# A decoder layer on one core: normalisation operands and sums moved to PSUM, and the passage from the recurrence to the attention rebuilt

## The chip, the cores and the metric

One core of one Trainium2 chip runs the whole program. The metric is the device time of one execution in microseconds.

## The reference

A post-norm decoder layer on `x` (32 sequences of 112 tokens, width 256) and a context (32 x 375 tokens, width 128), all fp32:

```python
v, q, lg = split(x @ W_in.T); q = silu(q); k = 1 - sigmoid(lg); g = log_sigmoid(lg)
# per head (2 heads of 128): S_t = exp(g_t) * S_{t-1} + k_t v_t^T ; o_t = q_t S_t
o = layernorm(o * sigmoid(x @ W_g1.T @ W_g2.T)) * ln_w ; x = layernorm(x + o @ W_out.T)
x = layernorm(x + softmax((x@Wq+bq) (ctx@Wk+bk)^T / 4) (ctx@Wv+bv) @ Wo + bo)   # 16 heads of 16
h = gelu(x @ W1.T + scale * x @ m1.T + b1)          # m1, m2: outer products of 16 tokens of x
x = layernorm(x + h @ W2.T + scale * h @ m2.T + b2)
```

## The kernel before

Three phases follow one another, each a block with a program per engine; barriers stand between them. Engines wait for one another through counting semaphores. `after(eng, sem, value)` waits when the value is positive, `there(g, N)` says whether group `g` exists, and `steps` writes out the first and last steps and loops over the rest.

**Recurrence** (`gla_phase`). 16 groups of two sequences (`GROUPS`), 224 tokens each. Every engine runs the same `step(g)`, in which groups at several stages meet: for `f = g + 2` TensorE projects `lg` and `q` into `lg_bank` and `q_bank`, VectorE clips them (`pre`), ACT turns them into logarithms and sigmoids (`ex`, `lp`, `sg`), VectorE takes a running sum (`cum`, the scan on line 664) and differences of it (`dist`), ACT exponentials of these (`dec`), POOL the products `kh` and `qh`. For `n = g + 1` come `v` and the gate. For `g` TensorE multiplies five levels of scores, VectorE copies the valid parts of each (`masked`, line 639) and TensorE multiplies by `v` into `o_bank`. For `g - 1` and `g - 2` VectorE forms `og` and `r1`, their statistics, and `on` (line 586) and `x1` (line 593), which TensorE transposes. `lp` is `ex` under another name. POOL also splits `x` into two parts (`cut_x`) and keeps `x1` plus a bias in `xres`.

**Attention** (`attention_phase`). 32 batches `b`, each of 12 slots. Keys and queries are projected ahead of use, split in three bf16 parts by POOL (`kp`, `qp`), stored by SP's queue to DRAM (`k_parts`, `q_parts`) and loaded in stacked rows (`KS`, `QS`, four buffers each, `load_stack`). From a stack TensorE computes scores whose row maxima VectorE takes (`nm`, line 1132, batch `b + 1` and `b + 2` ahead); their transpose `mT` goes by DMA into one row of `QS` (`shift_row`), against a row of `ones` in `KS`. Then come scores, exponentials (`PT`) and the product with `V`. All DMAs of the kernel are issued by SP in program order.

**The passage.** Some of the attention's first work is done in the recurrence's last steps, by the functions `early_sync`, `early_tensor`, `early_vector`, `early_scalar` and `early_pool`, called at the end of steps 14, 15 and 16: weights and context splits on VectorE (14 and 15), key and query projections of the first groups (15 and 16), the first values (16). At the attention's start buffers are cleared: VectorE clears `QS01`, `KS01`, `ones` and a bank, copies the identity and fills the mask columns of `V`; POOL clears `QS1x` and `KS1x`. Then step `p = -1` prepares the first maxima.

**Feed-forward** (`ffn_phase`). 8 groups of 448 tokens; per group TensorE makes eight tiles `h`, ACT the gelu, VectorE the high part `hT[0]`, POOL the low part (line 1562), TensorE the output. Extra low-rank terms go through `spread`, `tm`, `tmp`, `odd1` and `evens`. The input of the next group is split by VectorE (`xp` cast) and POOL (line 1566), ACT copies `odd1` from it, and TensorE's product with it comes half way through the output.

Of the kernel before, what the change touches and what calls it, by code (L numbers as in the profile page):

```python
# [5 lines left out]
F32 = mybir.dt.float32  # L6
# [11 lines left out]
SC, C = 375, 128  # L18
# [211 lines left out]
def early_tensor(pe, g, m):  # L230
# [14 lines left out]
    if g == 15:  # L245
# [3 lines left out]
        keys(0, 1, b)  # L249
        pe.wait_ge(s["k_sb"], 1)  # L250
# [19 lines left out]
def early_vector(dve, g, m):  # L270
# [9 lines left out]
    if g == 14:  # L280
# [47 lines left out]
def early_pool(pool, g, m, gla):  # L328
# [35 lines left out]
def gla_phase(nc, m, ctx, io):  # L364
# [20 lines left out]
    lp = ex  # L385
# [18 lines left out]
    rstd = sb("rstd", [S, 2, 2])  # L404
# [9 lines left out]
    a_bank = [a0, a1]  # L414
    N = GROUPS
# [5 lines left out]
    with nc.Block() as block:  # L421
# [30 lines left out]
        def _(pe):  # L452
            pe.wait_ge(s["w_in_low"], 1)

            def step(g, half, k):
                n, nk = g + 1, 1 - k
                if there(g + 2, N):

                    pe.wait_ge(s["x_low"], g + 3)
                    after(pe, s["pre_lg"], g + 2)  # L460
# [57 lines left out]
                for l in range(LEVELS):  # L518
# [4 lines left out]
                    if there(g, N):  # L523
# [5 lines left out]
                        mm.then_inc(s["a_ps"], 1)  # L529
                if isinstance(g, int) and g == 1:  # L530
# [10 lines left out]
                if there(g, N):  # L541
# [3 lines left out]
                    after(pe, s["og_done"], g)  # L545
# [11 lines left out]
        def _(dve):  # L557
# [9 lines left out]
            def step(g, half, k):  # L567
# [12 lines left out]
                def normalise():  # L580

                    if there(g - 1, N):
                        dve.wait_ge(s["rstd_done"], g)
                        after(dve, s["onT_ps"], g - 1)
                        for b in range(2):
                            ts = dve.tensor_scalar(on[:, b, :], og[:, b, :], mv[:, 0, b, 0:1], rstd[:, 0, b:b + 1], ALU.subtract, ALU.mult)
                        ts.then_inc(s["on_done"], 1)
                    if there(g - 2, N):
# [3 lines left out]
                        for b in range(2):  # L592
                            ts = dve.tensor_scalar(x1[k][:, b, :], r1[:, b, :], mv[:, 1, b, 0:1], rstd[:, 1, b:b + 1], ALU.subtract, ALU.mult)
# [23 lines left out]
                if there(g - 1, N) or there(g - 2, N):  # L617
# [5 lines left out]
                    bn.then_inc(s["mv_done"], 1)  # L623
                if there(f, N):
# [33 lines left out]
                if there(f, N):  # L658
# [3 lines left out]
                    dve.wait_ge(s["l_done"], f + 1)  # L662
# [1024 lines left out]
```

## Time and profile before

| | us |
|---|---|
| median of 3 runs | 1019.66 (1017.63 to 1021.75) |
| profiled execution | 1018.53 |
| its span | 1016.7 |
| TensorE, VectorE busy | 887.1, 827.1 |
| ACT, POOL busy | 578.2, 595.7 |
| mean granted clock | 0.957 |

The busy time is a mean over three phases, so the rows further down take it stretch by stretch. The granted clock is that of TensorE, as a share of its upper level.

### The profile page before, as it was taken

To read this page: it belongs to the slowest core of one execution; us is meant where nothing else is said; L and a number is where in the kernel's file an instruction comes from. 1 tells how busy PE (TensorE), PEld (TensorE's weight loads), DVE (VectorE), ACT (ScalarE), POOL (GpSimd) and SP (SyncE) were. 2 spreads that over 40 slices of the span, in tenths; PEclk is the share of its full clock that TensorE was granted. 3 is DMA by queue.
4 is the path that set the end of the run, shared out by engine and by line. 5 is a ranking of instruction groups with operands and counts; after the bars stand their busy time and mean duration, and the time that the engine had idled before them with its cause. 6 is when DMAs were issued, how large, how long until landed. Compare 5 with 4: busy or idle time off the path is not lost. (4 is left out here: it accounts for less than half of the span.)

```text
span 1016.7 us, 28110 instructions
## 1 busy us (share of the span) xinstructions
PE 887.1 (87%) x9208; PEld 738.7 (73%) x9208; DVE 827.1 (81%) x1622; ACT 578.2 (57%) x1204; POOL 595.7 (59%) x665
## 2 busy tenths in 40 slices
PE   3688988988673899999999999999855999999996
PEld 2587888888562677777777777777634788888985
DVE  3689999999847778888888888888836788888884
ACT  0676666666331577878888888877642223323331
POOL 3878878877668656666666666666012444444332
PEclk9799999999985999999999999999985999999999
DMA  4101101100234877777777777777303000000001
GB/s 140 37 11 36 37 21 33 36 18 18 55 74 117 191 178 183 192 194 189 190 192 192 193 191 187 189 185 183 89 4 105 3 22 6 23 23 23 23 19 36
DMA packets 84279, 97.54 MB, mean 96 GB/s; under 512 B 33091, under 2 KB 77317, under 8 KB 81029
## 3 DMA queue, kind: packets, MB, share of 16 engines
q1 hardware_dynamic: 84212, 96.69, 37.6%
q8 instruction: 37, 0.61, 0.2%
q14 instruction: 30, 0.24, 0.1%
HBM read 68.63 MB, written 27.87 MB: 95 GB/s over the span
## 5 line engine op out<-in xcount | busy, mean ns | idle before, releaser
L1132 DVE TENSOR_REDUCE nm<-bank 112x1 bf16<-112x375 f32 (+1 forms) x352 | 244.7, 720 | 47.5 <-PE bank L1032 46.6
L1166 ACT ACTIVATE PT<-bank 128x448 f32<-128x448 f32 x384 | 205.0, 546 | 63.8 <-PE bank L1045 57.7
L1032 PE MATMUL bank<-KS,QS 126*112 126x375 bf16 x512 | 145.2, 336 | 8.2 <-DMA QS<-q_parts 4.4
L1045 PE MATMUL bank<-QS,KS 127*128 127x112 bf16 x1536 | 139.8, 214 | 2.8 <-ACT PT L1166 2.3
L1562 POOL TENSOR_TENSOR hT<-h,hT 128x448 fp32r<-128x448 f32 x64 | 79.2, 1272 | 103.7 <-DVE hT L125 103.7
L1045 PEld LDWEIGHTS bank<-QS,KS 127*128 127x128 bf16 x1536 | 95.8, 98 | 37.5 <-ACT PT L1166 10.3
L527 PE MATMUL bank<-qh,kh 128*112 128x112 f32 x640 | 78.4, 272 | 31.5 <-DVE aT L639 31.5
L125 POOL CAST kp<-kf 128x375 bf16<-128x375 f32 x64 | 31.9, 499 | 118.7 <-DMA k_parts<-kp 55.1
L132 PEld LDWEIGHTS bank<-w,hT 128*112 128x112 f32 x768 | 92.2, 175 | 12.2 <-issue 6.0
L1010 PE MATMUL bank<-PT,V 128*17 128x112 f32 (+1 forms) x3072 | 99.6, 262 | 0.1
L132 PE MATMUL bank<-w,hT 128*112 128x256 f32 x768 | 96.9, 282 | 3.1 <-POOL hT L1562 2.9
L527 PEld LDWEIGHTS bank<-qh,kh 128*112 128x112 f32 x640 | 71.6, 184 | 38.3 <-DVE aT L639 37.1
L1527 ACT ACTIVATE h<-bank,b 128x448 f32<-128x448 f32 x64 | 40.8, 637 | 100.2 <-PE bank L1397 97.7
L132 PE MATMUL bank<-xp,w 128*128 128x448 f32 x384 | 92.7, 377 | 1.7 <-DVE w L1488 1.7
L794 POOL TENSOR_TENSOR kh<-kk,dec 128x256 f32<-128x256 f32 (+1 forms) x64 | 58.4, 913 | 51.1 <-ACT dec L747 51.1
L1010 PEld LDWEIGHTS bank<-PT,V 128*17 128x17 f32 (+1 forms) x3072 | 67.6, 103 | 25.9 <-ACT PT L1166 11.8
L132 PEld LDWEIGHTS bank<-xp,w 128*128 128x128 f32 x384 | 74.3, 195 | 9.7 <-DVE w L1488 2.4
L132 PE MATMUL bank<-wvp,ctxp 128*128 128x256 f32 x288 | 61.3, 322 | 11.2 <-issue 9.7
L132 PE MATMUL bank<-xp,w_inp 128*128 128x224 f32 x384 | 54.0, 303 | 18.9 <-POOL xp L764 18.9
L125 DVE CAST hT<-h 128x448 fp32r<-128x448 f32 x64 | 70.3, 1169 | 0.0
L1032 PEld LDWEIGHTS bank<-KS,QS 126*112 126x112 bf16 x512 | 54.7, 131 | 18.0 <-DVE nm L1132 7.2
L132 PEld LDWEIGHTS bank<-xp,w_inp 128*128 128x128 f32 x384 | 51.3, 218 | 20.2 <-POOL xp L764 10.5
(182 smaller groups left out, 1998.9 us busy)
## 6 DMA issues: line engine op xcount, KB each, us to landing
k_parts<-kp SPq DMA_DIRECT2D x32, 562.5 KB, 5.1
KS<-k_parts SPq DMA_DIRECT2D x32, 562.5 KB, 5.4
KS<-k_parts SPq DMA_DIRECT2D x32, 375.0 KB, 6.0
ctxr<-in_ctxT SPq DMA_DIRECT2D x32, 187.5 KB, 3.1
KS<-k_parts SPq DMA_DIRECT2D x32, 187.5 KB, 6.2
q_parts<-qp SPq DMA_DIRECT2D x16, 336.0 KB, 3.6
QS<-q_parts SPq DMA_DIRECT2D x32, 168.0 KB, 5.8
xT<-in_xT SPq DMA_DIRECT2D x16, 224.0 KB, 2.8
```

The costliest lines, as they stand in the source:

```text
L125: return eng.tensor_copy(out, a)
L132: mm = pe.matmul(out, a[x], b[y], start=start and i == 0, stop=stop and i == 2)
L527: mm = pe.matmul(a_bank[(k * LEVELS + l) % 2][0:S, j * S:(j + 1) * S], kh[k][:, l, j, :], qh[k][:, l, j, :], start=True, stop=True)
L794: pool.tensor_tensor(blocks(kh[k][:, l], run), blocks(kk, run), blocks(dec[:, l], run), ALU.mult)
L1010: mm = pe.matmul(pv_bank[32 * i:32 * i + v.shape[1], u * S:(u + 1) * S], v, PT[(j * SLOTS + slot) % RING][:, i * S:(i + 1) * S], start=(c ...
L1032: mm = pe.matmul(mx_bank[bank_of(g, h - first)][0:S, 0:SC], QS[kk][jj][0:SHIFT_ROW, h, :], KS[kk][jj][0:SHIFT_ROW, h, :], start=True, stop ...
L1045: mm = pe.matmul(st_bank[slot % 2][:, i * S:(i + 1) * S], KS[k][j][:, u * 4 + i, CHUNK[c]:CHUNK[c] + 128], QS[k][j][:, u * 4 + i, :], star ...
L1132: dve.tensor_reduce(nm[:, first:first + n], src, AX.X, ALU.max, negate=True).then_inc(s["max_done"], 1)
L1166: act.activation(PT[(j * SLOTS + slot) % RING][:, :], st_bank[slot % 2][:, 0:W], ACT.Exp).then_inc(s["pt_done"], 1)
L1527: act.activation(h[:, t, :], h_bank[t % len(h_bank)][:, 0:FT], ACT.Gelu, bias=b1[:, t:t + 1]).then_inc(s["gelu_done"], 1)
L1562: pool.tensor_tensor(hT[1][:, t, :], h[:, t, :], hT[0][:, t, :], ALU.subtract).then_inc(s["h_low"], 1)
```

## The change

In the recurrence `rstd` moves to PSUM (the first columns of `o_bank`), and the normalisation reads it as a second tensor, broadcast along the row. The logarithm for `lg` is written back to `lg_bank` and the scan reads it there; ACT's joint logarithm and exponential are split in two each, and the exponential for `lg` is taken later, behind the copy of `x1T`. TensorE waits for other semaphores accordingly. In the passage, the calls of the early functions move and take names, clearing is done on 32-bit views, and the setup of the attention is shared by VectorE, ACT and POOL; SP's queue gets another order. In the feed-forward phase two pieces of VectorE's work move. The core of the diff:

```diff
+def heads(a):
+
+    return a[:, :].rearrange("p (h n) -> p h n", h=NH)
...
+KEYS, WEIGHTS, CONTEXT, VALUES = "keys", "weights", "context", "values"
...
-    if g == 15:
+    if g == KEYS:
         pe.wait_ge(s["w_low"], 2)
         pe.wait_ge(s["ctx_low"], 1)
         keys(0, 0, a)
         keys(0, 1, b)
+    if g == 15:
...
-    if g == 14:
+    if g == WEIGHTS:
...
-    if g == 15:
+    if g == CONTEXT:
...
-        pool.memset(t["QS00"][:, :, :], 0.0)
-        pool.memset(t["KS00"][:, :, :], 0.0).then_inc(s["cleared"], 1)
+        pool.memset(t["QS00"][:, :, :].bitcast(F32), 0.0)
+        pool.memset(m.flat00[:, :].bitcast(F32), 0.0).then_inc(s["cleared"], 1)
...
+    rstd = o_bank[0:S, 0:4].rearrange("p (i b) -> p i b", i=2)
...
-                    after(pe, s["pre_lg"], g + 2)
+                    after(pe, s["cum_done"], g + 2)
+                    after(pe, s["f_done"], (g + 2) * 2)
...
+                    if l == 3 and isinstance(g, int) and g == 15:
+                        early_tensor(pe, KEYS, m)
...
-                    after(pe, s["og_done"], g)
+                    after(pe, s["on_done"], g)
+                    after(pe, s["x1_done"], g - 1)
...
-                            ts = dve.tensor_scalar(on[:, b, :], og[:, b, :], mv[:, 0, b, 0:1], rstd[:, 0, b:b + 1], ALU.subtract, ALU.mult)
+                            ts = dve.scalar_tensor_tensor(on[:, b, :], og[:, b, :], mv[:, 0, b, 0:1], rstd[:, 0, b:b + 1].to_broadcast([S, E]), ALU.subtract, ALU.mult)
...
-                            ts = dve.tensor_scalar(x1[k][:, b, :], r1[:, b, :], mv[:, 1, b, 0:1], rstd[:, 1, b:b + 1], ALU.subtract, ALU.mult)
+                            ts = dve.scalar_tensor_tensor(x1[k][:, b, :], r1[:, b, :], mv[:, 1, b, 0:1], rstd[:, 1, b:b + 1].to_broadcast([S, E]), ALU.subtract, ALU.mult)
...
+                if isinstance(g, int) and g == 16:
+                    early_vector(dve, CONTEXT, m)
...
-                    dve.tensor_tensor_scan(cum[:, :, :].rearrange("p g s -> p (g s)"), keep[:, :], lp[:, 0, :], 0.0, ALU.mult, ALU.add).then_inc(s["cum_done"], 1)
+                    dve.tensor_tensor_scan(cum[:, :, :].rearrange("p g s -> p (g s)"), keep[:, :], lg_bank[:, 0:W], 0.0, ALU.mult, ALU.add).then_inc(s["cum_done"], 1)
                 masked(1)
+                if isinstance(g, int) and g == 15:
+                    early_vector(dve, WEIGHTS, m)
...
+                if isinstance(g, int) and g == 17:
+                    early_scalar(act, VALUES, m)
...
-                    act.activation(lp[:, :, :], ex[:, :, :], ACT.Ln, bias=m.one[:, :]).then_inc(s["l_done"], 1)
-                    act.wait_ge(s["l_done"], f + 1)
+                    act.activation(lg_bank[:, 0:W], ex[:, 0, :], ACT.Ln, bias=m.one[:, :]).then_inc(s["l_done"], 1)
+                    act.activation(ex[:, 1, :], ex[:, 1, :], ACT.Ln, bias=m.one[:, :]).then_inc(s["l_done"], 1)
+                    act.wait_ge(s["l_done"], f * 2 + 2)
                     after(act, s["k_done"], f)
                     after(act, s["q_done"], f)
-                    act.activation(sg[:, :, :], lp[:, :, :], ACT.Exp, scale=-1.0).then_inc(s["f_done"], 1)
+                    act.activation(sg[:, 1, :], ex[:, 1, :], ACT.Exp, scale=-1.0).then_inc(s["f_done"], 1)
...
+                if isinstance(g, int) and g == 15:
+                    early_scalar(act, KEYS, m)
...
+                    act.wait_ge(s["cum_done"], f + 1)
+                    act.activation(sg[:, 0, :], lg_bank[:, 0:W], ACT.Exp, scale=-1.0).then_inc(s["f_done"], 1)
+                    act.wait_ge(s["f_done"], f * 2 + 2)
...
-            sp.dma_start(wo[:, :, :], io["Wo_units"]).then_inc(s["w_here"], 16)
-            sp.dma_start(upper[:, :], io["c_upper"]).then_inc(s["w_here"], 16)
-            sp.wait_ge(s["ones_done"], 2)
-            sp.dma_start(KS[0][0][SHIFT_ROW:SHIFT_ROW + 1, :, :], ones[:, :]).then_inc(s["ones_in"], 16)
-            sp.dma_start(KS[0][1][SHIFT_ROW:SHIFT_ROW + 1, :, :], ones[:, :]).then_inc(s["ones_in"], 16)
...
+                    if second:
+                        shift_row(b + 1, 1 - j, nk)
+                        store_queries(p)
...
+                    if first:
+                        sp.wait_ge(s["ones_done"], 1)
+                        sp.dma_start(KS[0][0][SHIFT_ROW:SHIFT_ROW + 1, :, :], ones[:, :]).then_inc(s["ones_in"], 16)
+                        sp.wait_ge(s["cleared"], 2)
+                        sp.dma_start(KS[0][1][SHIFT_ROW:SHIFT_ROW + 1, :, :], ones[:, :]).then_inc(s["ones_in"], 16)
+                        sp.wait_ge(s["ones_done"], 2)
+                        load_stack(b + 3, p + 1 + j, 1 - j, nk)
+                        sp.dma_start(wo[:, :, :], io["Wo_units"]).then_inc(s["w_here"], 16)
+                        sp.dma_start(upper[:, :], io["c_upper"]).then_inc(s["w_here"], 16)
...
+                    if first:
+                        sp.wait_ge(s["cleared"], 3)
+                        sp.wait_ge(s["ones_done"], 3)
...
-            pe.wait_ge(s["w_here"], NW)
...
-            dve.memset(QS[0][1][:, :, :], 0.0)
-            dve.memset(KS[0][1][:, :, :], 0.0).then_inc(s["ones_done"], 1)
             dve.memset(ones[:, :], 1.0).then_inc(s["ones_done"], 1)
+            dve.memset(QS[0][1][:, :, :].bitcast(F32), 0.0).then_inc(s["ones_done"], 1)
             dve.memset(pv_bank[:, :], 0.0)
-            dve.tensor_copy(idb[:, :], m.ident[:, :])
-            for k in range(2):
-                for j in range(2):
-                    for c in range(CHUNKS):
-                        dve.tensor_copy(V[k][:, j, c, 0:NH * VW + 1:VW], vmask[:, c:c + 1].to_broadcast([128, NH + 1]))
+            for j in range(2):
+                ms = dve.memset(QS[1][j][:, :, :].bitcast(F32), 0.0)
+            ms.then_inc(s["ones_done"], 1)
...
+            act.activation(idb[:, :], m.ident[:, :], ACT.Copy)
+            a = vmask[:, 0:CHUNKS]
+            src = bass.AP(tensor=a.tensor, offset=a.offset, ap=[list(a.ap[0]), [0, 2], [1, CHUNKS], [0, NH + 1]])
+            for k in range(2):
+                act.activation(V[k][:, :, :, 0:NH * VW + 1:VW], src, ACT.Copy)
...
+            pool.memset(flat[0][1][:, :].bitcast(F32), 0.0).then_inc(s["cleared"], 1)
             for j in range(2):
-                pool.memset(QS[1][j][:, :, :], 0.0)
-                ms = pool.memset(KS[1][j][:, :, :], 0.0)
+                ms = pool.memset(flat[1][j][:, :].bitcast(F32), 0.0)
...
+            def spread_rows(g):
+
+                dve.wait_ge(s["even2_in"], (g + 1) * LR * 16)
+                for r in range(LR):
...
+                    tt = dve.tensor_tensor(spread[rows, :, :], src, own_rows[rows, :, :], ALU.mult)
+                tt.then_inc(s["spread_done"], 1)
...
+                        if y == 0 and there(g, N):
+                            spread_rows(g)
...
+                if there(g + 1, N):
+
+                    after(dve, s["h_ps"], (g + 1) * TILES)
+                    after(dve, s["odd2_done"], g + 1)
+                    high(dve, x[0][:, :, :], m.x1T[:, :, bass.ds((g + 1) * FT, FT)]).then_inc(s["xh_done"], 1)
```

VectorE, from the end of step 14 of the recurrence to step 15 (`wk`, `wv` are the attention's weights, `p0` and `p1` their high and low parts, `ctxr` a raw context, `mv` the statistics). Before:

```order
L639 COPY_PREDICATED aT0<-masks,bank 112x448 [waits g_a_ps,g_a_masked]
L282 MEMSET ctxr 128x1 [waits a_w_here]
L283 TENSOR_SCALAR bqs<-bq 128x2
L125 CAST wkp0<-wk 128x256
L125 CAST wvp0<-wv 128x256
L288 TENSOR_TENSOR wkp1<-wk,wkp0 128x256 [waits a_w_high]
L288 TENSOR_TENSOR wvp1<-wv,wvp0 128x256
L125 CAST ctxp00<-ctxr 128x376 [waits a_ctx_in,a_ctx_clear]
L278 TENSOR_TENSOR ctxp01<-ctxr,ctxp00 128x376 [waits a_ctx_high]
L600 TENSOR_TENSOR r1<-bank,xr1 112x512 [waits g_xr_in1,g_att_ps]
L605 TENSOR_TENSOR og<-bank,gate0 112x512 [waits g_gate_done,g_o_ps]
```

and now, in step 15:

```order
L657 COPY_PREDICATED aT1<-masks,bank 112x4x48 [waits g_o_ps,g_a_ps,g_a_masked]
L657 COPY_PREDICATED aT1<-masks,bank 112x4x80 [waits g_a_ps,g_a_masked]
L293 MEMSET ctxr 128x1 [waits a_w_here]
L294 TENSOR_SCALAR bqs<-bq 128x2
L125 CAST wkp0<-wk 128x256
L125 CAST wvp0<-wv 128x256
L299 TENSOR_TENSOR wkp1<-wk,wkp0 128x256 [waits a_w_high]
L299 TENSOR_TENSOR wvp1<-wv,wvp0 128x256
L125 CAST ctxp00<-ctxr 128x376 [waits a_ctx_in,a_ctx_clear]
L289 TENSOR_TENSOR ctxp01<-ctxr,ctxp00 128x376 [waits a_ctx_high]
L657 COPY_PREDICATED aT1<-masks,bank 112x4x3x16 [waits g_a_ps,g_a_masked]
L657 COPY_PREDICATED aT1<-masks,bank 112x28x8 [waits g_a_ps,g_a_masked]
```

The eight operations of the splits have moved from between the steps to behind the second masked copy of step 15.

SP's queue at the attention's start (`KS01` is the buffer of the second batch, `KS10` of the third, and `k_parts<-kp` and `q_parts<-qp` are stores to DRAM). Before, from the store of the second batch's keys:

```order
L941 DMA k_parts<-kp 128x6x375 [waits a_k3]
L946 DMA ctxr<-in_ctxT 128x375 [waits a_ctx_low]
L952 DMA q_parts<-qp 128x12x112 [waits a_q3]
L910 DMA KS01<-k_parts 48x1x6000 [waits a_kscr_in]
L910 DMA KS01<-k_parts 32x1x6000
L910 DMA KS01<-k_parts 16x6000
L914 DMA QS01<-q_parts 48x1x1792 [waits a_qscr_in]
L914 DMA QS01<-q_parts 32x1x1792
L914 DMA QS01<-q_parts 16x1792
L941 DMA k_parts<-kp 128x6x375 [waits a_k3]
L946 DMA ctxr<-in_ctxT 128x375 [waits a_ctx_low]
L923 DMA QS00<-mT 1x16x112 [waits a_mT_sb]
```

and now:

```order
L934 DMA QS01<-q_parts 32x1x1792
L934 DMA QS01<-q_parts 16x1792
L981 DMA wo<-in_Wo_units 128x512
L982 DMA upper<-in_c_upper 128x448
L987 DMA ctxr<-in_ctxT 128x375 [waits a_ctx_low]
L992 DMA KS10<-ones 1x16x375 [waits a_ones_done,a_cleared]
L992 DMA KS11<-ones 1x16x375
L943 DMA QS00<-mT 1x16x112 [waits a_mT_sb]
L960 DMA q_parts<-qp 128x12x112 [waits a_q3]
L973 DMA k_parts<-kp 128x6x375 [waits a_k3]
L987 DMA ctxr<-in_ctxT 128x375 [waits a_ctx_low]
L930 DMA KS10<-k_parts 48x1x6000 [waits a_kscr_in]
```

The load of stack 1 now stands ahead of the constants; `mT`'s row stands ahead of the stores of the second query group and the third keys, where it stood behind them.

VectorE in a feed-forward group, behind the last high part of `hT`. Before:

```order
L125 CAST hT0<-h 128x448 [waits f_gelu_done]
L1473 SCALAR_TENSOR_TENSOR tm<-bank,scale,own_batch 128x448 [waits f_t_ps]
L125 CAST tmp0<-tm 128x448 [waits f_tm_done]
L1477 TENSOR_TENSOR tmp1<-tm,tmp0 128x448 [waits f_tmh_done]
L78 REGISTER_ALU
L125 ISA [waits f_odd2_done,f_h_ps]
L125 COPY xp0<-x1T 128x896
L1492 ISA
L125 CAST evens<-even1 96x1024 [waits f_even1_in]
```

and now:

```order
L125 CAST hT0<-h 128x448 [waits f_gelu_done]
L78 REGISTER_ALU
L125 ISA [waits f_odd2_done,f_h_ps]
L125 COPY xp0<-x1T 128x896
L1530 SCALAR_TENSOR_TENSOR tm<-bank,scale,own_batch 128x448 [waits f_t_ps]
L125 CAST tmp0<-tm 128x448 [waits f_tm_done]
L1534 TENSOR_TENSOR tmp1<-tm,tmp0 128x448 [waits f_tmh_done]
L1544 ISA
L125 CAST evens<-even1 96x1024 [waits f_even1_in]
```

The copy of `x1T` to `xp0` has moved ahead of `tm`.

## Rows read from the trace of the kernel before

**Rows 1.** Busy by stretch: us, PE, PEld, DVE, ACT, POOL, clock, DMA share, GB/s.

```profile
134.71:149.87 15.16, 13.43 (x113) 12.58 (x112) 14.90 (x35) 10.41 (x16) 11.89 (x15) 1.00 0.09 30
257.60:307.40 49.80, 32.09 (x203) 27.95 (x201) 29.86 (x70) 14.58 (x32) 32.67 (x37) 0.88 0.30 75
307.40:340.20 32.80, 16.58 (x61) 11.89 (x62) 26.19 (x36) 7.23 (x14) 22.78 (x18) 0.62 0.53 130
```

**Rows 2.** Waits of TensorE, 75 to 250 us (total, times, longest).

```profile
PE bank L527 <- DVE aT L639: 19.5, 22, 1.6
```

**Rows 3.** VectorE groups by shape, 100 to 200 us (busy us, mean ns).

```profile
L593 DVE TENSOR_SCALAR x<-r,mv,rstd 112x256 f32<-112x256 f32 x12 | 14.3, 1228 | 0.0
L664 DVE TENSOR_TENSOR_SCAN cum<-keep,ex 128x448 f32<-128x448 f32 x6 | 10.8, 1795 | 0.0
L586 DVE TENSOR_SCALAR on<-og,mv,rstd 112x256 f32<-112x256 f32 x14 | 7.8, 595 | 0.0
```

**Rows 4.** Timeline in one recurrence step (start us, us, instruction).

```profile
139.89 2.38 DVE L593 TENSOR_SCALAR x<-r,mv,rstd 112x256 f32<-112x256 f32 x2
...
140.93 1.19 POOL L798 TENSOR_TENSOR kh<-kk,dec 128x448 f32<-128x448 f32 x1
...
149.87 2.36 PE L132 MATMUL bank<-xp,w_inp 128*128 128x224 f32 x19
```

**Rows 5.** Line 664, all 16 (ns min/median/max, first and last start us).

```profile
L664 DVE TENSOR_TENSOR_SCAN cum<-keep,ex x16: 1092/1794/1872, 28.5 to 250.8; 128x448 f32<-128x448 f32 x16
```

**Rows 6.** Line 593, 278 to 281 us, the same columns.

```profile
L593 DVE TENSOR_SCALAR x<-r,mv,rstd x2: 405/406/406, 279.0 to 279.3; 112x256 f32<-112x256 f32 x2
```

**Rows 7.** Tile `tm`, 880 to 882 us, the same columns.

```profile
L1473 DVE SCALAR_TENSOR_TENSOR tm<-bank,scale,own_batch x1: 685/685/685, 881.6 to 881.6; 128x448 f32<-128x448 f32 x1
```

**Rows 8.** Timeline, the last steps of the recurrence.

```profile
269.88 2.88 DVE L283 TENSOR_SCALAR bqs<-bq 128x2 f32<-128x2 f32 x1
...
274.64 0.68 DVE L600 TENSOR_TENSOR r<-bank,xr 112x512 f32<-112x512 f32 x1
...
280.08 1.83 PE L527 MATMUL bank<-qh,kh 128*112 128x112 f32 x8 [6.77 <-DVE aT L639]
```

**Rows 9.** Timeline, from the recurrence's end to the first scores.

```profile
310.32 5.06 DVE L1087 MEMSET KS<- 127x6000 bf16 x1 [1.20 <-issue]
...
316.40 6.95 DVE L1094 COPY V<-vmask 128x17 f32<-128x17 f32 x12
...
320.83 0.58 POOL L125 CAST qp<-qf 128x448 bf16<-128x448 f32 x1
...
323.75 1.15 DVE L1107 TENSOR_TENSOR ctxp<-ctxr,ctxp 128x376 fp32r<-128x376 f32 x1
...
332.44 0.85 POOL L1254 TENSOR_TENSOR kp<-kr,kp 128x375 bf16<-128x375 f32 x1
...
334.70 0.25 ACT L1192 ACTIVATE mT<-bank 16x112 bf16<-16x112 bf16 x1 [1.12 <-PE bank L1058]
...
340.21 0.36 PE L1045 MATMUL bank<-QS,KS 127*128 127x112 bf16 x4 [0.22 <-DMA KS<-ones]
```

**Rows 10.** DMA issues: KB each, median us to landing.

```profile
k_parts<-kp SPq DMA_DIRECT2D x32, 562.5 KB, 5.1
...
QS<-q_parts SPq DMA_DIRECT2D x32, 168.0 KB, 5.8
...
QS<-mT SPq DMA_DIRECT2D x32, 3.5 KB, 2.8
```

**Rows 11.** Waits of TensorE, 850 to 975 us.

```profile
PE bank L132 <- ACT odd L1541: 3.8, 5, 0.8
PE bank L132 <- POOL hT L1562: 1.3, 5, 0.3
```

**Rows 12.** Timeline in one feed-forward group.

```profile
898.23 2.45 DVE L1458 TENSOR_TENSOR spread<-even,own_rows 32x256 f32<-32x256 f32 x4
```

**Rows 13.** Line 605, 100 to 200 us, the columns of rows 5.

```profile
L605 DVE TENSOR_TENSOR og<-bank,gate x7: 676/689/693, 105.0 to 196.0; 112x512 f32<-112x512 f32 x7
```

More of the change, by code:

```diff
@@ L311, in values @@
         act.activation(dims_of(t["V0"][:, 0, i, :]), out[:, 0:E].rearrange("p (h d) -> p h d", h=NH), ACT.Identity, scale=t["vmask"][:, i:i + 1]).then_inc(s["v_sb"], 1)
-    if g == 15:
+    if g == KEYS:
         act.wait_ge(s["ready"], 1)
@@ L316, in early_scalar @@
         keys(0, 1, b)
+    if g == 15:
         queries(0, 0, a)
@@ L322, in early_scalar @@
         queries(1, 0, a)
+    if g == VALUES:
         values(0, b)
@@ L832, in attention_phase @@
     idb = sb("idb", [128, 128], BF16)
-    KS = [[sb(f"KS{k}{j}", [SHIFT_ROW + 1, NH, SC], BF16) if k or j else m.att["KS00"] for j in range(2)] for k in range(2)]
+    flat = [[sb(f"KS{k}{j}", [SHIFT_ROW + 1, NH * SC], BF16) if k or j else m.flat00 for j in range(2)] for k in range(2)]
+    KS = [[heads(a) for a in row] for row in flat]
     QS = [[sb(f"QS{k}{j}", [SHIFT_ROW + 1, NH, S], BF16) if k or j else m.att["QS00"] for j in range(2)] for k in range(2)]
@@ L932, in keep_tokens, with store_queries @@
                             sp.dma_start(m.lt[part, bass.ds(b, 1)].rearrange("a t e -> t (a e)"), x2[j][first:first + 2 * LR:2, :]).then_inc(lt_out[j], 16)
+                def store_queries(p):
+                    if there(p + 2, N):
+                        sp.wait_ge(s["q3"], p + 3)
+                        apart(sp, m)
+                        sp.dma_start(qscr[bass.ds((p + 2) * 2, 2)].rearrange("b c t p n -> p (b c t) n"), qp[:, :, :, :, :].rearrange("p b c t n -> p (b c t) n")).then_inc(s["qscr_in"], 16)
                 for j in range(2):
                     b = p * 2 + j
+                    first, second = (isinstance(b, int) and b == x for x in (-2, -1))
                     keep_tokens(b - 2, j)
+                    if second:
+                        shift_row(b + 1, 1 - j, nk)
+                        store_queries(p)
                     if there(b + 3, B):
@@ L1073, in step @@
                             if slot == 7:
+                                if isinstance(b, int) and b == 1:
+                                    pe.wait_ge(s["w_here"], NW)
                                 pe.wait_ge(s["aN_done"], b)
@@ L1114, in step @@
                         if there(b - 1, B) and slot == 4:
+                            if isinstance(b, int) and b == 1:
+                                dve.wait_ge(s["w_here"], NW)
                             dve.wait_ge(s["zb_done"], b * 3 - 1)
@@ L1451, in step @@
                 if there(g, N):
-                    dve.wait_ge(s["even2_in"], (g + 1) * LR * 16)
-                    for r in range(LR):
-                        rows = slice(32 * r, 32 * r + 32)
-                        a = even2[rows, r:E:LR]
-                        src = bass.AP(tensor=a.tensor, offset=a.offset, ap=[list(a.ap[0]), [0, LR], list(a.ap[1])])
-                        tt = dve.tensor_tensor(spread[rows, :, :], src, own_rows[rows, :, :], ALU.mult)
-                    tt.then_inc(s["spread_done"], 1)
+                    if isinstance(g, int) and g == 0:
+                        spread_rows(g)
                     dve.wait_ge(s["spread_done"], g + 1)
@@ L1477, in step @@
                     dve.tensor_tensor(tmp[1][:, :], tm[:, :], tmp[0][:, :], ALU.subtract).then_inc(s["tm_low"], 1)
-                if there(g + 1, N):
-                    after(dve, s["h_ps"], (g + 1) * TILES)
-                    after(dve, s["odd2_done"], g + 1)
-                    high(dve, x[0][:, :, :], m.x1T[:, :, bass.ds((g + 1) * FT, FT)]).then_inc(s["xh_done"], 1)
                 if isinstance(g, int) and g == -1:
```

30 lines of the change are left out of this document (13 added, 17 removed).

## The prediction

> **What bounds the kernel now.** I read the busy time by stretch first, then the waits of TensorE, then groups by shape and timelines. The kernel has three phases with different limits. In the recurrence (to about 307 us) one step takes 15.16 us, from one start of the projections of `lg` and `q` to the next at 149.87 [rows 1, 4]. In it VectorE is busy for 14.90 us, TensorE for 13.43, ACT for 10.41 and POOL for 11.89 [rows 1]. TensorE waits only for VectorE's masked copies, 19.5 us over 75 to 250, that is 1.7 us in each of 11.5 steps [rows 2]. So VectorE sets the step, and TensorE would set it 1.7 us lower. The passage (257.6 to 340.2) leaves TensorE half idle: 32.09 of 49.80 us and 16.58 of 32.80 us, the latter at a mean granted clock of 0.62 [rows 1]; there it is latencies and clearing that set the time. The attention behind it is not touched. In the feed-forward phase TensorE is the bound, with waits of 3.8 and 1.3 us in 125 us [rows 11].
>
> **The change, part by part**, as a sum against the profiled execution's 1018.53 us (span 1016.7).
>
> *Recurrence step.* The two `on` operations (line 586) take 595 ns each and the two `x1` operations (593) 1228 ns [rows 3]. With POOL idle, the second kind took 406 ns [rows 6]; in the step the pair starts at 139.89 and ends at 142.27, just after POOL's products end at 142.12 [rows 4]. So some 0.2 and 0.8 us of each are waiting for POOL. The new form is a scalar_tensor_tensor with one tensor in SBUF and one in PSUM. The trace has one of that kind: `tm`, 685 ns for 448 elements [rows 7]; the scans' and others' rate near one element per ns gives about 0.48 us for 256. From below it is bounded by the 406 ns of the SBUF form, from above by the 1228 ns of today's, if it waits as before. I take 0.48, since `tm` is the nearest in kind. Four of them: 2 x 0.595 + 2 x 1.228 - 4 x 0.48 = 1.73 us less. The scan takes 1795 ns [rows 3] and 1092 at best [rows 5]; reading `lg_bank` in PSUM and only `keep` in SBUF it should keep to the 1.09, 0.70 less. VectorE then has 14.90 - 1.73 - 0.70 = 12.47 us of work, less than TensorE's 13.43. The step becomes TensorE's: between 13.43 and, if VectorE's distances (still two SBUF inputs, and now moved in time against POOL's work) are each caught by POOL, about 14.3, which is 13.43 plus the 0.8 to 0.9 us that one wait for POOL costs now. I take 13.6. From 73.6 us on, twelve steps gain 1.56 each: 18.7. The steps before that are filled by first loads and start-up; I give them 1.
>
> One rule speaks against this edit: the Trainium skill (VectorE: DVE Perf Modes, Why PSUM operands drop a tier) says that an fp32 operation of one source runs at two elements a cycle from SBUF and at one with an operand in PSUM. Its formula for the two would be 194 and 392 ns, an estimate from that page, so four operations would lose 0.8 us a step where POOL doesn't interfere. The trace has the SBUF form at 406 ns with nothing beside it [rows 6], so it doesn't show the faster rate, and by the row nothing is lost there.
>
> *What the step pays.* ACT does two logarithms of 448 in place of one of 896, and two exponentials, one of them late: two more instructions, about 0.5 us. With 10.41 of 15.16 us busy [rows 1] it has room for it in 13.6. `lg_bank` is free only after that late exponential. It stands behind ACT's copy of `x1T`, which follows transposes that TensorE does ahead of the last level of scores, the output projection and the output product, some 4 us of its work; the exponential and the hand-over need under 2. Cost 0, with that work as cover; uncovered it would be up to 2 us a step. The output product now waits for `on_done` and `x1_done`, both long past then: 0.
>
> *Passage, recurrence side.* Now VectorE splits the attention's weights and first context between steps 14 and 15, 269.88 to 274.64, in part caught by POOL's clearing; TensorE then stands still for 6.77 us before its third level [rows 8]. Afterwards that work sits behind the second mask of step 15, when TensorE has matmuls to do. That takes 4.8 us off the path of `r1`, `og` and the statistics. Steps 14 and 15 also have the cheaper normalisation (1.7 us each), 3.2 in all. The key projections are done inside step 15, so POOL, whose `xres` is the phase's last instruction, starts its splitting earlier, and the end at 307.4 [rows 1] can move with the rest. Together 8 us.
>
> *Passage, attention side.* VectorE now clears `KS` for 5.06 us and fills `V` for 6.95 [rows 9]; it splits the third context only at 323.75 and so begins the maxima at 324.9, and the first mT comes at 334.70. Afterwards these 12.0 us are off VectorE; ACT fills `V` and `idb` ahead of the evictions that TensorE's first projections wait for, which I put at 2.4 us given back. So the maxima start 9.6 us earlier and mT comes at 325.1. Its row is issued in some 0.6 and lands 2.8 us later [rows 10], at 328.5; today the scores wait for `ones` rows issued behind it too, until 340.21 [rows 9]. From 340.2 to 328.3 or so it is 11.9 us. Against this stands SP's new order: the stores of the second query group and the third keys, and the load of stack 2, stand behind the wait for mT. POOL clears three `KS` at half of 5.06 each, 7.6 us, then splits queries (from 320.83 to 324.5 now) and keys (6.2 us, to 333.3) [rows 9], is done 18 us after the phase starts, and store 5.1 and loads 4 + 5.8 [rows 10] bring stack 2 to about 32.5, while the first scores start at 21 and want it 8 us later, at 29. I charge 4 us. Passage: 8 + 11.9 - 4 = 15.9.
>
> *Feed-forward.* The cast of the next group's `x` moves ahead of `tm` and `tmp`, into VectorE's wait for `t_ps`, so POOL gets it 1.6 us sooner and TensorE's wait for `odd` goes. `spread`, 2.45 us [rows 12], moves into the wait for the second pair of outputs, so `hT` starts earlier and the wait for it goes. The waits are 3.8 + 1.3 over five groups [rows 11]; there are seven turns, the first two with less, I reckon: 6.5 us. At most 7.1, at least 3 if POOL's own chain of products stays late.
>
> *Sum*: 1 + 18.7 + 15.9 + 6.5 = 42.1, so 976.4 us against 1018.53. The median of the runs lies 1.1 above the profiled execution: 977.
>
> **Rivals.**
> A (mine): 977; its own range 968 to 984.
> B, everything fits: the step falls to 13.45 and stack 2 isn't late. 1.8 + 4 us less: 971. For it: TensorE's own 13.43 [rows 1].
> C, collisions stay: VectorE's distances and POOL meet in the new timing, a step of 14.3. 12 x 0.7 = 8.4 more: 985. For it: POOL and VectorE lose about 1 us a step each to one another now.
> D, the change doesn't do what it says in the step: an operation with one SBUF tensor waits for POOL like today's. Nothing of 18.7 + 1 comes: 997. Against it: `og` on line 605, one operand in PSUM and one in SBUF, takes 676 to 693 ns with POOL at work [rows 13]. The Trainium skill (SBUF — State Buffer, SBUF: two separate sides) gives the lock to operations in a two-port mode or with two SBUF inputs, which is also against D.
> E, the passage gains nothing: SP's wait for mT ahead of the stores starves the second and third batches by as much as was won. 977 + 15.9: 993.
> F, slower: `lg_bank` released late. If ACT's exponential came after the start of TensorE's next projections, TensorE would stand still at each step's head. It has about 2 us of cover; to eat all 43 us over 14 steps it must be 3 us beyond that, 5 later than I reckon. Then 1025.
>
> **How the numbers follow.** A 0.52, B 0.20, C 0.12, D 0.08, E 0.05, F 0.03. The forecast is A's 977. From 960 (B with 10 us more, mostly from the passage, whose parts I reckoned) to 992 it holds A, B and C and leaves out D, E and F, 0.16. A change of 0.5%, 5 us, is about what a measurement tells from none; only F is on the slower side, and a half of its size would be no change: faster 0.97, same 0.01, slower 0.02.
>
> **What would show it.** In the profile after: the step's period (13.6; 13.45 B, 14.3 C, 15.1 D); the two normalising lines at about 480 ns and the scan at 1.1 us; TensorE's wait for masks under 0.3 us a step; no wait of `lg_bank`'s product for ACT (F). The first scores 62.7 us behind the start of step 14, where it is 340.2 - 257.6 = 82.6 now, then a wait of some 4 us for `QS` in batch 0. In the feed-forward phase a period about 1 us shorter and no wait for `odd`. I would be most wrong if the passage's order of queues gave another chain than the one that I followed.

## The result, and the profile after

The changed kernel takes 1006.55 us (median of 4 runs, 1005.66 to 1008.46) beside 1018.64 of the kernel before (4 runs): a ratio of 0.9879, 95% interval [0.9851, 0.9906]. The forecast was 977, the range 960 to 992: faster, which is the way that was forecast, but by 12 us and not 42, and outside the range. The profiled execution took 1006.48, its span is 1004.4. In the rows DVE is VectorE, ACT ScalarE, POOL GpSimd, and PE TensorE.

First the busy times by stretch, the columns of rows 1: one recurrence step, the start of step 14 to the last instruction of the recurrence, and from there to the first scores.

```profile
138.14:151.77 13.63, 13.51 (x113) 12.47 (x112) 13.48 (x35) 10.58 (x18) 11.21 (x15) 1.00 0.12 35
233.32:277.90 44.58, 31.27 (x206) 27.33 (x204) 25.66 (x71) 14.81 (x32) 29.57 (x37) 0.91 0.35 90
277.90:299.14 21.24, 13.74 (x62) 9.66 (x63) 16.22 (x23) 7.64 (x16) 16.33 (x15) 0.79 0.58 147
```

These answer to [rows 1]: the step fell from 15.16 to 13.63 us, the stretches behind it from 49.8 to 44.6 and from 32.8 to 21.2. The first scores come at 299.14 us, 41.1 earlier than before. So far nearly everything is there that was forecast. The waits of TensorE from 75 to 230 us hold one row, against 19.5 us in [rows 2]:

```profile
PE bank L566 <- DVE aT L657: 0.2, 1, 0.2
```

The groups of VectorE by shape from 100 to 200 us answer to [rows 3]:

```profile
L665 DVE TENSOR_TENSOR dist<-cum 128x192 f32<-128x192 f32 x14 | 12.4, 887 | 0.0
L682 DVE TENSOR_TENSOR_SCAN cum<-keep,bank 128x448 f32<-128x448 f32 x8 | 8.6, 1080 | 0.0
L609 DVE SCALAR_TENSOR_TENSOR x<-r,mv,bank 112x256 f32<-112x256 f32 x16 | 6.9, 475 | 0.0
L602 DVE SCALAR_TENSOR_TENSOR on<-og,mv,bank 112x256 f32<-112x256 f32 x16 | 6.9, 474 | 0.0
```

The normalisations take 475 ns and the scan 1080, as forecast. The first row is new: in the kernel before, the same 14 distances (there line 647) took 351 ns each.

```profile
L647 DVE TENSOR_TENSOR dist<-cum 128x192 f32<-128x192 f32 x14 | 4.9, 351 | 0.0
```

What is missing was lost behind 299 us. ScalarE's waits from 300 to 760 us, first in the kernel after (two rows), then in the kernel before from 340 to 760, where its longest was this one and none had "issue" as its releaser:

```profile
ACT PT L1211 <- PE bank L1084: 72.9, 104, 7.9
ACT PT L1211 <- issue: 23.3, 4, 6.7
```

```profile
ACT PT L1166 <- PE bank L1045: 57.7, 97, 2.4
```

Four times ScalarE stood still, for 4.7 to 6.7 us, while it waited for no semaphore that the profile shows. The timeline around the first of them (after; start us, us, instruction, and in brackets the idle time before it):

```profile
410.04 0.54 ACT L1211 ACTIVATE PT<-bank 128x448 f32<-128x448 f32 x1 [0.50 <-PE bank L1084]
410.48 0.57 ACT L1246 ACTIVATE kf<-bank,bk 128x375 f32<-128x375 f32 x1
...
411.22 0.36 PE L1084 MATMUL bank<-QS,KS 127*128 127x112 bf16 x4
...
417.57 0.98 ACT L1211 ACTIVATE PT<-bank 128x448 f32<-128x448 f32 x2 [6.52 <-issue]
...
418.17 0.56 PE L1084 MATMUL bank<-QS,KS 127*128 127x112 bf16 x4 [5.37 <-ACT PT L1211]
```

The scores were there from about 411.6; the exponential that reads them began at 417.57, and TensorE waited 5.37 us for it. `kf` at 410.48 is the last instruction in ScalarE's loop body, the exponential at 417.57 the first: the stall is at the loop's back edge. The loop makes five turns of four batches, so it has four back edges. Busy times of the four intervals, from one copy of `mT` to the next, in which the stalls lie:

```profile
405.31:426.67 21.36, 15.46 (x187) 11.51 (x188) 11.02 (x24) 10.27 (x25) 6.77 (x10) 0.84 0.47 120
465.35:484.78 19.43, 15.38 (x187) 11.44 (x188) 11.46 (x24) 10.31 (x26) 6.77 (x10) 0.82 0.58 146
523.47:545.48 22.01, 15.87 (x187) 12.09 (x188) 11.29 (x24) 10.38 (x25) 6.69 (x10) 0.77 0.50 130
584.16:604.28 20.12, 15.31 (x187) 11.42 (x188) 11.40 (x24) 10.30 (x25) 6.77 (x10) 0.83 0.55 140
sum 82.92, PE 62.02 PEld 46.46 DVE 45.16 ACT 41.27 POOL 27.00; mean PE 15.51 PEld 11.62 DVE 11.29 ACT 10.32 POOL 6.75
```

A batch without a stall takes about 13.0 us at a granted clock of 1.00, so the four cost 82.92 - 52 = 30.9 us: 23.3 are the stalls themselves, the rest the refilling and the lower granted clock behind them (0.77 to 0.84 over these intervals, for the same 187 matmuls 2.3 to 3 us more of TensorE's time than in an interval without a stall, below).

The queue that brings instructions (q14) points to what ScalarE waited for. Its row over the whole span, in the kernel before and after:

```profile
q14 instruction: 30, 0.24, 0.1%
```

```profile
q14 instruction: 48, 0.39, 0.2%
```

From 440 to 640 us, a stretch that holds three of the four stalls, the kernel before has no row for this queue, the kernel after this one:

```profile
q14 instruction: 16, 0.13, 0.3%
```

The whole account, in profiled spans (before minus after): the recurrence up to step 14 gained 24.3 (257.60 - 233.32), the stretch to its end 5.2, the one to the first scores 11.6. From there to the last `mT` it lost 37.2 (397.4 before: 340.21 to 737.6; 434.6 after: 299.14 to 733.7), and from that to the end it gained 8.4 (279.1, 270.7). The sum is 12.3, and so do the spans differ. Of the 37.2 lost, 30.9 are the four intervals above; 7.7 went at the start of the attention, where the second interval of `mT` takes 20.07 us and took 12.34 (the wait for stack 2, taken up below), and the rest gained 1.4.

### The profile page after: what moved, and what is told of

The parts are those of the page before. It is cut to its first block and busy times, and to the rows that moved or that the text cites. A ratio compares the mean times of both kernels' runs of the same rounds, so it can differ in the third digit from the quotient of the medians.

```text
span 1004.4 us, 28166 instructions
## 1 busy us (share of the span) xinstructions
PE 889.9 (89%) x9208; PEld 739.7 (74%) x9208; DVE 786.4 (78%) x1610; ACT 582.8 (58%) x1239; POOL 568.9 (57%) x664
## 5 line engine op out<-in xcount | busy, mean ns | idle before, releaser
L1084 PE MATMUL bank<-QS,KS 127*128 127x112 bf16 x1536 | 143.0, 217 | 23.4 <-ACT PT L1211 23.2
L1071 PE MATMUL bank<-KS,QS 126*112 126x375 bf16 x512 | 147.4, 340 | 11.9 <-DMA QS<-q_parts 7.4
L1084 PEld LDWEIGHTS bank<-QS,KS 127*128 127x128 bf16 x1536 | 98.3, 100 | 59.4 <-ACT PT L1211 31.5
L1049 PE MATMUL bank<-PT,V 128*17 128x112 f32 (+1 forms) x3072 | 102.3, 266 | 0.2
L132 PEld LDWEIGHTS bank<-xp,w 128*128 128x128 f32 x384 | 73.6, 193 | 9.5 <-DVE w L1540 2.3
L125 DVE CAST hT<-h 128x448 fp32r<-128x448 f32 x64 | 67.8, 1070 | 16.0 <-ACT h L1579 12.7
L540 PE MATMUL bank<-qh,kh 128*112 128x112 f32 x640 | 74.0, 267 | 4.1 <-DVE aT L657 4.1
L540 PEld LDWEIGHTS bank<-qh,kh 128*112 128x112 f32 x640 | 69.3, 179 | 8.5 <-DVE aT L657 7.0
L132 PE MATMUL bank<-wvp,ctxp 128*128 128x256 f32 x288 | 64.3, 334 | 9.2 <-issue 7.6
L132 PEld LDWEIGHTS bank<-xp,w_inp 128*128 128x128 f32 x384 | 50.4, 215 | 19.5 <-POOL xp L788 9.8
```

What stands on the lines that cost most here:

```text
L125: return eng.tensor_copy(out, a)
L132: mm = pe.matmul(out, a[x], b[y], start=start and i == 0, stop=stop and i == 2)
L540: mm = pe.matmul(a_bank[(k * LEVELS + l) % 2][0:S, j * S:(j + 1) * S], kh[k][:, l, j, :], qh[k][:, l, j, :], start=True, stop=True)
L1049: mm = pe.matmul(pv_bank[32 * i:32 * i + v.shape[1], u * S:(u + 1) * S], v, PT[(j * SLOTS + slot) % RING][:, i * S:(i + 1) * S], start=(c ...
L1071: mm = pe.matmul(mx_bank[bank_of(g, h - first)][0:S, 0:SC], QS[kk][jj][0:SHIFT_ROW, h, :], KS[kk][jj][0:SHIFT_ROW, h, :], start=True, stop ...
L1084: mm = pe.matmul(st_bank[slot % 2][:, i * S:(i + 1) * S], KS[k][j][:, u * 4 + i, CHUNK[c]:CHUNK[c] + 128], QS[k][j][:, u * 4 + i, :], star ...
```

## The experiments

All times are medians; each ratio is to runs of the kernel before on the same chip. In the built programs ScalarE's attention loop has 272 instructions, waits and register instructions counted. It begins at place 420 of ScalarE's program in the kernel before and at place 439 in the changed one, since the recurrence and the setup now hold 19 instructions more ahead of it.

### Is it the place of the loop?

**The kernel before, 19 places further on.** At the head of ScalarE's part of the attention:

```
+            for _ in range(19):
+                apart(act, m)
```

`apart` issues one semaphore increment.

> The kernel before with 19 semaphore increments, and nothing else, at the head of ScalarE's part of the attention, so that its attention loop (272 instructions, run five times) stands where it stands in the changed kernel. Theory of place: ScalarE's instructions have to be read again at each turn of the loop, because of where the loop stands among them. Then this kernel gets the four stalls of 6 to 8 us of the changed kernel (PT waiting for issue, 20 to 30 us in all between 400 and 650 us), the instruction queue q14 moves some 48 packets where it moves 30, and the time is 1040 to 1050 us. Rival 1, the stalls come of the new order of SP's queue or of more transfers in the passage: no stall, 30 packets, 1018 to 1021 us. Rival 2, they come of ScalarE's added work in the recurrence and the setup: the same as rival 1.

1050.13 us, ratio 1.0299 [1.0265, 1.0333]: 33 us lost by 19 instructions that do none of the layer's work, the upper end of what was expected. ScalarE's waits, and q14 over the span:

```profile
ACT PT L1168 <- issue: 25.6, 4, 6.7
```

```profile
q14 instruction: 50, 0.40, 0.2%
```

There are four such waits again. Nothing of the change is in this kernel. SP's new order and ScalarE's added work are therefore not needed for the stalls; both rivals fall.

**The changed kernel, 16 and 32 places further on.** The same loop of increments, with 16 and with 32.

> The changed kernel with 16 semaphore increments more at the head of ScalarE's part of the attention. Theory of place, if the instructions are held in blocks of 256 of which two are there at a time: a loop of 272 touches three blocks only where it begins within the last 16 places of one, so that 16 places further on it fits. Then no stall of ScalarE for issue in the attention, 30 to 34 packets of q14, and 1006.5 less 28 to 30, that is 976 to 980 us. If the place matters but the blocks are other than that: the stalls stay, 1007. Rivals 1 and 2 (SP's order, ScalarE's added work): the stalls stay, 1006 to 1009.

> As with 16, but 32 increments. Theory of place: 976 to 980 us, no stall. If the margin is just beyond 16 (a block's edge elsewhere by some instructions), this one is quick where the one with 16 is not. Rivals 1 and 2: 1006 to 1009 with the four stalls.

973.76 us, ratio 0.9556 [0.953, 0.9582], and 972.43 us, 0.9546 [0.9521, 0.9572]. From 290 to 760 us no wait for issue is left among ScalarE's, and q14 moves, in both:

```profile
q14 instruction: 28, 0.23, 0.1%
```

The next two intervals of `mT` in the kernel with 32, where the first stall was:

```profile
404.11:417.57 13.46, 13.04 (x187) 9.96 (x188) 10.80 (x24) 10.63 (x26) 7.31 (x10) 1.00 0.73 188
417.57:430.41 12.84, 12.84 (x187) 9.84 (x187) 11.21 (x23) 10.48 (x25) 9.62 (x13) 1.00 0.72 174
```

More instructions, and 33 to 34 us less (976 to 980 us were expected): only the place has changed. So the change as such is worth 43 to 45 us; it was 42.1 in the sum.

**The first turn written out.** `steps(act, -1, 2, ...)` becomes `steps(act, -1, 4, ...)` for ScalarE alone, which puts the loop at place 627.

> The changed kernel with the first turn of ScalarE's attention loop written out ahead of it (four batches), so that the loop has four turns and begins 188 instructions later. The work and its order are the same on every engine. Theory of place: the loop lies in two blocks, no stall, and one back edge fewer: 976 to 980 us. Rivals 1 and 2: at most one stall goes with the back edge: 999 to 1007.

974.45 us, 0.9573 [0.9541, 0.9605]. One back edge went, and with it all the stalls, not one. No increment stands in this kernel, so it isn't the increments that cure.

**How wide is the bad stretch?** The kernel before with 10 and with 27 increments, one run each (of 0.5% nothing can be told, of 30 us it can).

> The kernel before with 10 semaphore increments at the head of ScalarE's part of the attention: its loop begins at place 430 of the program. It is without stalls at 420 (before) and 455 (changed, 16 more) and has them at 439. Theory, blocks of 256 of which two are held, and a loop of 272: the stalls are there for at most 15 neighbouring places, so that of this kernel (430) and the one with 27 (447) at most one has them, at 1048 to 1051 us, and the other takes 1016 to 1020. Rival (another rule, by which any place between 421 and 454 may be bad): both have them.

> As with 10, but 27 increments: the loop begins at place 447. Theory: not both this one and the one at 430 have the stalls; with 1048 to 1051 us for one of them at most. Rival: both.

1016.56 and 1051.73 us, the second with this among ScalarE's waits; the seven lie at the same four back edges, three of them with a second wait 1.6 to 2.3 us long just behind the first:

```profile
ACT PT L1168 <- issue: 26.1, 7, 5.6
```

Quick at 420 and 430 (the kernel before) and at 455, 471 and 627 (the changed one); slow at 439 (both) and 447 (before). The slow stretch holds at least 9 and at most 24 places. The Trainium skill (Runtime: NRT & Kernel Launch, Instruction fetch mechanics) states that most engines hold 512 instructions, in two blocks of 256, and that a taken branch to a place outside them has to wait for a transfer. An estimate from that page: a loop of 272 touches three blocks only if it begins in the last 15 places of one. The runs agree with it (at most one of 430 and 447, 17 apart, was slow) and do not show 15 itself. They would put a block's edge between 448 and 454 of this count, which is no multiple of 256; no run shows what accounts for the difference.

### What each edit gives, with the loop at a good place

All on the changed kernel with 32 increments (972.4 us).

**Normalisation, scan, and both, from SBUF again.** The first edit changes `x1` as it does `on`; in the second the late exponential reads `ex` too.

```
+    rstd = sb("rstd", [S, 2, 2])
-    rstd = o_bank[0:S, 0:4].rearrange("p (i b) -> p i b", i=2)
...
-    ts = dve.scalar_tensor_tensor(on[:, b, :], og[:, b, :], mv[:, 0, b, 0:1], rstd[:, 0, b:b + 1].to_broadcast([S, E]), ALU.subtract, ALU.mult)
+    ts = dve.tensor_scalar(on[:, b, :], og[:, b, :], mv[:, 0, b, 0:1], rstd[:, 0, b:b + 1], ALU.subtract, ALU.mult)
```

```
-    act.activation(lg_bank[:, 0:W], ex[:, 0, :], ACT.Ln, bias=m.one[:, :]).then_inc(s["l_done"], 1)
+    act.activation(ex[:, 0, :], ex[:, 0, :], ACT.Ln, bias=m.one[:, :]).then_inc(s["l_done"], 1)
...
-    dve.tensor_tensor_scan(cum[:, :, :].rearrange("p g s -> p (g s)"), keep[:, :], lg_bank[:, 0:W], 0.0, ALU.mult, ALU.add).then_inc(s["cum_done"], 1)
+    dve.tensor_tensor_scan(cum[:, :, :].rearrange("p g s -> p (g s)"), keep[:, :], ex[:, 0, :], 0.0, ALU.mult, ALU.add).then_inc(s["cum_done"], 1)
```

> The changed kernel with the 32 increments (972.4 us), and the two normalisations of the recurrence as in the kernel before: tensor_scalar, with rstd in SBUF. Theory (what they cost was waiting for GpSimd, over an operation with nothing in PSUM): each x1 operation takes 0.8 to 1.2 us again where it meets GpSimd's products, on 0.6, so VectorE's work in a step goes from about 12.5 to 13.7-14.2 us, the step from 13.65 to 14.0-14.4, and the time is 978 to 984 us. Rival (the gain of the recurrence comes of the scan and the split logarithm, the normalisation only filled a gap): the step stays at 13.65, 972 to 974.

> The changed kernel with the 32 increments, and the scan reading its second operand from SBUF again: ScalarE writes the first logarithm back to ex in SBUF and takes the late exponential from there; the split into two logarithms and two exponentials stays. Theory: the scan takes up to 1.8 us again in place of 1.08, VectorE goes from 12.5 to 13.2 us a step, still under TensorE's 13.4, so the step is 13.65 to 13.9 and the time 972 to 977. Rival (VectorE is still what sets the step, and each of its 0.7 us counts): 14 x 0.7 more, 982.

> Both of these together: normalisations and scan with all operands in SBUF, everything else of the changed kernel and the 32 increments kept. Theory: VectorE is back at about 14.9 us a step, the step at 14.9 to 15.2, 14 x 1.4 = 20 us more than 972.4: 989 to 995. Rival (ScalarE's split, not the operands' place, gave part of the gain): 980 to 986.

986.35 us (0.9698 [0.968, 0.9717]), 986.61 (0.9688 [0.9666, 0.971]) and 999.94 (0.9831 [0.9811, 0.9851]): 13.9, 14.2 and 27.5 more. The steps take 14.44, 14.30 and 15.15 us where they took 13.65. The first was to cost 6 to 12, the second none to 5 and both 17 to 23; all three cost more, the two add up, and the rival named for the scan (VectorE still sets the step) came nearest. The groups of VectorE, 100 to 200 us, say why. Normalisation back (three rows), then scan back (three rows), then neither (three rows):

```profile
L609 DVE TENSOR_SCALAR x<-r,mv,rstd 112x256 f32<-112x256 f32 x14 | 16.6, 1226 | 0.0
...
L682 DVE TENSOR_TENSOR_SCAN cum<-keep,bank 128x448 f32<-128x448 f32 x7 | 7.5, 1073 | 0.0
...
L665 DVE TENSOR_TENSOR dist<-cum 128x192 f32<-128x192 f32 x14 | 4.9, 347 | 0.0
```

```profile
L682 DVE TENSOR_TENSOR_SCAN cum<-keep,ex 128x448 f32<-128x448 f32 x7 | 13.6, 1948 | 0.0
L663 DVE TENSOR_TENSOR dist<-cum 128x256 f32<-128x256 f32 x15 | 11.6, 771 | 0.0
L665 DVE TENSOR_TENSOR dist<-cum 128x192 f32<-128x192 f32 x14 | 7.0, 498 | 0.0
```

```profile
L665 DVE TENSOR_TENSOR dist<-cum 128x192 f32<-128x192 f32 x14 | 12.4, 885 | 0.0
L682 DVE TENSOR_TENSOR_SCAN cum<-keep,bank 128x448 f32<-128x448 f32 x8 | 8.6, 1079 | 0.0
...
L663 DVE TENSOR_TENSOR dist<-cum 128x256 f32<-128x256 f32 x14 | 6.2, 446 | 0.0
```

In these rows the operation that grows long is one with two SBUF inputs, or in the old SBUF form, and which one it is changes with what stands beside GpSimd's work. The scan's edit changes only where its operand lies; that of the normalisation changes place and form (`scalar_tensor_tensor` for `tensor_scalar`) together, and these two were not run apart. With everything moved to PSUM it is one distance per step. In the step at 138.14 that is this one, beside GpSimd's `xres`:

```profile
147.61 1.46 POOL L807 TENSOR_TENSOR xres<-x,bo_rows 112x512 f32 x1
```

```profile
147.86 1.43 DVE L665 TENSOR_TENSOR dist<-cum 128x192 f32<-128x192 f32 x1
```

So 1.0 us of the 2.4 taken off comes back there. Of the loss of 13.9 in the first of these runs, 10.0 are there when the last projections of `lg` and `q` start (229.01 us against 218.96) and 13.2 at the first `mT` (308.02 against 294.78): 3.2 are lost in the recurrence's last steps and the passage.

**Queries and keys ahead of the row of maxima, on SP.** At batch -1:

```
                     if second:
-                        shift_row(b + 1, 1 - j, nk)
                         store_queries(p)
                     if there(b + 3, B):
...
+                    if second:
+                        shift_row(b + 1, 1 - j, nk)
```

> The changed kernel with the 32 increments, and SP's order at batch -1 changed: the stores of the second queries and the third keys now stand before the row of maxima, which SP waits 7.6 us for (its queries were ready at 288.5 us, its keys at 294.1, the maxima at 294.8). Theory (TensorE's wait of 5.8 us for QS near 312 us is that order's): the stores begin at 288.6 and 294.2 and not at 295.75 and 296.4, stack 2 lands 2 to 3 us earlier, and the time is 969 to 971. Rival (the load of stack 2 waits for its own transfers and for the batch ahead of it, not for SP): the wait stays at 5 to 6 us, 972 to 973.

969.39 us, 0.9523 [0.9504, 0.9542], 3.0 less and the fastest of all. TensorE's wait, first in the changed kernel with 32 increments, then here (waits from 296 to 330 us):

```profile
PE bank L1071 <- DMA QS<-q_parts: 5.8, 1, 5.8
```

```profile
PE bank L1072 <- DMA QS<-q_parts: 1.8, 2, 1.2
```

**VectorE's order in the feed-forward phase as before**: the cast of `x` behind `tmp`, `spread` behind the statistics.

```
-                        if y == 0 and there(g, N):
-                            spread_rows(g)
...
-                    if isinstance(g, int) and g == 0:
-                        spread_rows(g)
+                    spread_rows(g)
```

> The changed kernel with the 32 increments (972.4 us), and VectorE's order in the feed-forward phase as before: the cast of the next group's x behind tmp, spread behind the statistics. Theory (this order alone gives the phase's gain): TensorE waits again for odd and hT, a turn takes 28.6 to 28.8 us and not 27.3, five turns and the two at the ends: 979 to 980 us. Rival (the phase gains by starting earlier or by ScalarE's place in its program, not by this order): 972 to 974.

983.07 us, 0.9663 [0.9645, 0.9681], 10.6 more in the medians, 3 more than the 979 to 980 expected, though the turns take the 28.8 us that were expected, and not 27.3. From the last `mT` to the end it is 279.5 us, against 271.9 in the profiled run with 32 increments and 270.3 in that with 16, whose first turn is 1.5 us shorter. TensorE's waits of [rows 11] are back (820 to 945 us):

```profile
PE bank L132 <- ACT odd L1592: 3.9, 5, 0.8
PE bank L132 <- POOL hT L1613: 1.0, 4, 0.2
```

**`idb` and the columns of `V` on VectorE again**: ScalarE's three instructions out, VectorE's 13 copies back behind its clearing.

```
+            dve.tensor_copy(idb[:, :], m.ident[:, :])
+            for k in range(2):
+                for j in range(2):
+                    for c in range(CHUNKS):
+                        dve.tensor_copy(V[k][:, j, c, 0:NH * VW + 1:VW], vmask[:, c:c + 1].to_broadcast([128, NH + 1]))
```

> The changed kernel with the 32 increments, and idb and the columns of V filled by VectorE in 13 copies again, behind its clearing, ScalarE's three left out. Theory (these 7 us stood on the path to the maxima): VectorE is free at about 289 and not 282.4, TensorE's first row scores wait for it or for the third context, 3 us of it are covered by VectorE's present idle time, and the time is 975 to 979. Rival (the load of the first stack sets the start of the scores): 972 to 973.

973.18 us, 0.9572 [0.9552, 0.9592]: no difference that can be told, so the theory (975 to 979) was wrong here and the rival right. VectorE in this run:

```profile
281.24 4.13 DVE L1137 COPY V<-vmask 128x17 f32<-128x17 f32 x12
285.27 0.35 DVE L125 CAST ctxp<-ctxr 128x376 fp32r<-128x376 f32 x1
285.77 0.55 DVE L1150 TENSOR_TENSOR ctxp<-ctxr,ctxp 128x376 fp32r<-128x376 f32 x1
286.49 0.94 DVE L1177 TENSOR_REDUCE nm<-bank 112x2 bf16<-112x750 f32 x1 [0.17 <-PE bank L1071]
```

The row of the twelve copies lasts 4.13 us here and lasted 6.95 before [rows 9], and they are over when the first row scores arrive. That leaves the clearing and SP's order of loads for what this part of the passage gained; no run shows either of them alone.

## Why the prediction was wrong, point by point

**The step that failed** is "The attention behind it is not touched." In the code it was not. But the change puts 19 instructions ahead of ScalarE's attention loop, and at its new place every back edge had to fetch instructions over again: 30.9 us lost, a mechanism that neither the sum nor a rival held. The same 19 in the kernel before cost 33 us, 16 more in the changed one give 33 back. The prediction counted ScalarE's added instructions for what they cost to execute (0.5 us a step, with room for it), not for what they push along.

**The recurrence**: 13.6 forecast, 13.63 measured; C (14.3) and D (15.1) did not come. The reason was only half right. VectorE was to have 12.47 us of work a step; it has 13.48, because a distance took over a wait of 1 us. TensorE (13.51) and VectorE are level, not TensorE ahead with 1 us to spare, and the two experiments, in which 0.7 us more of VectorE's work lengthen the step by 0.65 to 0.8, show it. The steps before 73.6 us gained more than the 1 us that they were given (the fourth start of the projections of `lg` and `q` came at 73.56 and comes at 70.31), and one step in the kernel before, from 195.37 to 212.14, took 16.8 us where the others take 15.2; so it is 24.3 at step 14 where 19.7 were summed. The 0.48 us for a normalisation came true (475 ns), but one of its reasons does not hold: the scans do not run near one element per ns, they take 1092 ns for 448 [rows 5].

**The passage**: 5.2 for 8 on the recurrence's side, 11.6 for 11.9 on the attention's. On the first TensorE's longest wait for masks fell from 6.77 us [rows 8] to 3.6, 3.2 less where 4.8 were to come off, and a wait for `on` grew to 3.5 (1.9 before). TensorE's waits, 233 to 278 us:

```profile
PE bank L540 <- DVE aT L657: 3.6, 1, 3.6
PE bank L515 <- DVE on L602: 3.5, 1, 3.5
```

On the second the total was right, and one of its causes was not: filling `V` is no longer on the path, on whichever engine it stands.

**Late stack 2**: TensorE waits 6.5 us for it in the kernel after, 4 were charged:

```profile
PE bank L1071 <- DMA QS<-q_parts: 6.5, 1, 6.5
```

The mechanism is shown: 3.0 us come back when the stores stand ahead.

**Feed-forward**: 8.4 for 6.5, and above the 7.1 that it set as the most; the waits for `odd` and `hT` went, as said. A turn fell from 28.8 to 27.3 us, 1.5 less, where the two waits make up 1.0. The other 0.5 is TensorE's own busy time (27.8 us for the same 187 matmuls, now 27.3); why it fell stays open.

**F**, `lg_bank` released late, did not come: TensorE has no wait for ScalarE in the steps. Without the stalls the kernel takes 972.4 to 973.8 us beside 977 forecast. That is luck in part: several terms are off by 2 to 5 us, and those errors nearly cancel.

## What to carry to other kernels

A loop's place in its engine's program can cost time by itself, here 31 to 34 us for a loop of 272 instructions: when an edit adds or removes instructions on an engine, count what stands ahead of the loops behind it, and look in the profile for an engine idle with "issue" once a turn and for packets of the instruction queue inside the loop. The cure is some instructions of padding, or one turn more written out. And an operation that no longer waits for another engine does not give back all of its wait: look for the one that stands beside the other engine's work next.

## What the runs showed of the hardware

A back edge that has to fetch costs ScalarE 4.7 to 6.7 us here (23.3 in four), with the transfer queues 47 to 58% busy around it, and 7.7 us of the kernel's time (30.9 / 4). With the stalls q14 moves 20 packets of about 8 KB more than the same kernel without (50 against 30, 48 against 28), five for each back edge. In the attention TensorE, VectorE and GpSimd have loops too, of 710, 186 and 92 instructions, and none of them showed a wait for issue at its turns.

The scan with both inputs in SBUF took 1948 ns on average beside GpSimd's work and 1080 with one in PSUM; the normalisation 1226 (tensor_scalar, all in SBUF, beside GpSimd's products) and 475 (scalar_tensor_tensor with `rstd` in PSUM).
